# Attention and routed feed-forward on one core: the result turned by 32x32 squares on VectorE and a DMA through DRAM in place of TensorE transposes

### What does this kernel compute?

```python
x = x + xattn(layernorm(x), ctx)                      # per batch: q, k, v projections, softmax, 128 wide
h = layernorm(x)
scores = where(rank < sampled_k, softmax(h @ router_w.T), 0)
for e in range(8):
    g, u = h @ gate_w[e].T, h @ up_w[e].T             # (.., 336)
    out = out + scores[..., e:e+1] * ((silu(g) * u) @ down_w[e].T)
x = x + out                                           # (64, 128, 128)
```

### What was edited?

For blocks 0 to 14 the scaled copy of ScalarE and the transposes of TensorE are gone. VectorE reads `y_bank` in tile 2 and writes `y_sb` with every square of 32x32 turned by itself; the sync queue writes the squares' rows of 32 values to a DRAM tensor in four DMAs, waits for them, and reads the result back with tokens on the partitions. The addition in tile 17 takes that copy from SBUF and applies the scale. Block 15 goes the old way. The waits of TensorE on `out_ready` that kept the transposes' bank apart are dropped or replaced by waits on `ptt_ready`.

```diff
+    y_kept = nc.dram_tensor("y_kept", (NT, P), F32, kind="Internal").ap()
...
+            def move_result(n):
+                sp.wait_ge(y_ready, n + 1)
+                for i in range(4):
+                    sp.dma_start(y_kept.rearrange("(j r) (i c) -> i r j c", r=32, i=4)[i],
+                                 y_sb[32 * i:32 * (i + 1), :].rearrange("r (j c) -> r j c", c=32))\
+                        .then_inc(y_moved, 16)
+                sp.wait_ge(y_moved, 64 * (n + 1))
+                sp.dma_start(y_tok[:].rearrange("p (b d) -> p b d", b=BB), y_kept.rearrange("(b p) d -> p b d", b=BB))\
+                    .then_inc(y_in, 16)
...
                     load_x(3, 1)
+                if is_block(t - 1) and not is_last(t - 1):
+                    move_result(t - 1)
                 if is_block(t + 3):
                     load_xt(t + 3)
...
-                    pe.wait_ge(ptt_ready, 3)
                 wait(pe, kt_ready, upto(n + 1))
-                wait(pe, out_ready, n - 2)
+                wait(pe, ptt_ready, n + 1)
...
                 elif dst is x1 and not is_early(n):
-                    wait(pe, out_ready, n - 3)
...
-                    if j == 15 and is_block(t - 1):
+                    if j == 15 and is_block(t - 1) and is_last(t - 1):
                         result_transposes(t - 1)
...
             def result_copy(n):
                 act.wait_ge(down_done, TILES * (n + 1))
-                wait(act, yt_done, n)
...
+                act.wait_ge(y_moved, 64 * n)
                 af(y_sb[:], y_bank[:], ACT.Copy, scale=y_scale[:, 1:2]).then_inc(y_ready, 1)
...
-                    if j == 3 and is_block(t - 1):
+                    if j == 3 and is_block(t - 1) and is_last(t - 1):
                         result_copy(t - 1)
...
+            def result_squares(n):
+                dve.wait_ge(down_done, TILES * (n + 1))
+                wait(dve, y_moved, 64 * n)
+                v.transpose(y_sb[:], y_bank[:]).then_inc(y_ready, 1)
+
             def result(n, par):
-                dve.wait_ge(yt_done, n + 1)
                 if not isinstance(n, int) or n >= 2:
                     dve.wait_ge(stored[par], 8 * (n - par))
+                if not is_last(n):
+                    dve.wait_ge(y_in, 16 * (n + 1))
+                    v.scalar_tensor_tensor(out_sb[par][:], y_tok[:].rearrange("p (b d) -> p b d", b=BB),
+                                           y_scale[:, 1:2], x2_all[:, n, :, :], ALU.mult, ALU.add)\
+                        .then_inc(out_ready, 1)
+                    return
+                dve.wait_ge(yt_done, 1)
                 v.tensor_tensor(out_sb[par][:], x1[:].rearrange("p (b d) -> p b d", b=BB), x2_all[:, n, :, :],
                                 ALU.add).then_inc(out_ready, 1)
...
                 if is_tile(TILES * t + j):
                     hidden(t, j)
...
+                    if j == LAG - 1 and is_block(t - 1) and not is_last(t - 1):
+                        result_squares(t - 1)
                     if is_tile(TILES * t + j - 1):
                         if j >= 1:
                             low(t, j - 1)
```

More of the change, by code:

```diff
@@ L192, in program @@
         hid_lo = [sb(f"hid_lo{k}", [P, NT], F16) for k in range(HRING)]
-        y_sb = sb("y_sb", [P, NT])
+        y_sb, y_tok = sb("y_sb", [P, NT]), sb("y_tok", [P, NT])
         out_sb = [sb(f"out_sb{k}", [P, BB, P]) for k in range(2)]
@@ L240, in program @@
         y_ready, yt_done, out_ready = sem("y_ready"), sem("yt_done"), sem("out_ready")
+        y_moved, y_in = sem("y_moved"), sem("y_in")
         stored = [sem(f"stored{k}") for k in range(2)]
@@ L266, in begun, with is_last @@
             return isinstance(t, int) and t == 0 and j < early
+        def is_last(n):
+            return isinstance(n, int) and n == BLOCKS - 1
         def is_early(n):
@@ L826, in result_copy @@
                 act.wait_ge(down_done, TILES * (n + 1))
-                wait(act, yt_done, n)
-                if isinstance(n, int) and n == 0:
-                    act.wait_ge(y_scale_ready, 1)
+                act.wait_ge(y_moved, 64 * n)
                 af(y_sb[:], y_bank[:], ACT.Copy, scale=y_scale[:, 1:2]).then_inc(y_ready, 1)
```

### What did one profiled run look like?

How to read it: one execution, slowest core, us unless ns; L and a number is a source line. 1 busy time by engine, 2 the same in 40 slices (tenths; PEclk the granted TensorE clock), 3 DMA queues, 4 the chain that set the end, 5 groups by cost and what they waited for, 6 DMA issues and landing times.

```text
span 767.8 us, 13807 instructions
## 1 busy us (share of the span) xinstructions
PE 753.3 (98%) x3771; PEld 375.5 (49%) x3771; DVE 620.0 (81%) x1365; ACT 566.3 (74%) x1002; POOL 574.1 (75%) x618
## 2 busy tenths in 40 slices
PE   8998999999999999999999999999999999999997
PEld 4544454444445445454544545445454544544443
DVE  6889788887878888787887978888787887878775
ACT  5988777777777776777767777776777767777654
POOL 2687978879696877969688696877969687686763
PEclk9999999999999999999999999999999999999999
DMA  9110201202030121202112030121202101010100
GB/s 345 49 34 15 48 22 35 50 14 56 15 83 15 41 57 27 55 14 67 27 26 64 5 81 14 41 54 26 55 14 67 29 15 29 1 41 1 29 1 27
DMA packets 58429, 32.44 MB, mean 42 GB/s; under 512 B 34960, under 2 KB 53520, under 8 KB 58384
## 3 DMA queue, kind: packets, MB, share of 16 engines
q1 hardware_dynamic: 58096, 31.43, 15.8%
q10 hardware_dynamic: 288, 0.48, 0.2%
HBM read 20.07 MB, written 4.22 MB: 32 GB/s over the span
## 4 chain that ended last, share of the span: by engine, by line
PE 83%; issue 5%; POOL 5%; DVE 3%; ACT 3%; DMA 1%; SPq 0%; POOLq 0%; DVEq 0%; ACTq 0%
PE bank L536 25%; PE bank L538 25%; PE bank L537 25%; POOL weighted L1072 3%; PE bank L424 2%; PE bank L446 1%; PE bank L435 1%; PE bank L532 1%; PE bank L519 1%; PE bank L491 1%; ACT silu L842 1%; DVE hid_lo L1390 1%; DVE bank L1384 1%; PE bank L510 1%; PE bank L504 1%
## 5 line engine op out<-in xcount | busy, mean ns | idle before, releaser
L1072 POOL TENSOR_TENSOR weighted<-silu,score_bc 128x512 f32<-128x512 f32 x336 | 428.3, 1285 | 136.3 <-ACT silu L842 131.4
L1384 DVE SCALAR_TENSOR_TENSOR bank<-bank,h_scale,weighted 128x512 f32<-128x512 f32 x336 | 252.8, 752 | 100.1 <-PE bank L538 85.9
L836 ACT ACTIVATE hid_hi<-bank 128x512 f16<-128x512 f32 x336 | 200.3, 596 | 154.2 <-DVE bank L1384 153.2
L842 ACT ACTIVATE silu<-bank,silu_scale 128x512 f32<-128x512 f32 x336 | 230.2, 685 | 22.1 <-PE bank L538 17.2
L1390 DVE TENSOR_TENSOR hid_lo<-bank,hid_hi 128x512 f16<-128x512 f32 x336 | 228.1, 679 | 13.4 <-ACT hid_hi L836 13.3
L536 PE MATMUL bank<-xn_lo,up_hi 128*128 128x512 f16 x336 | 127.4, 379 | 2.2 <-DVE hid_lo L1390 2.0
L536 PE MATMUL bank<-xn_lo,gate_hi 128*128 128x512 f16 x336 | 127.5, 380 | 1.3 <-ACT silu L842 1.3
L536 PE MATMUL bank<-hid_lo,down_hi 128*128 128x512 f16 x336 | 127.4, 379 | 0.5 <-DVE down_lo L1194 0.2
L537 PE MATMUL bank<-hid_hi,down_lo 128*128 128x512 f16 x336 | 127.3, 379 | 0.0
L538 PE MATMUL bank<-hid_hi,down_hi 128*128 128x512 f16 x336 | 127.3, 379 | 0.0
L538 PE MATMUL bank<-xn_hi,up_hi 128*128 128x512 f16 x336 | 127.3, 379 | 0.0
(11 more groups left out here) (186 smaller groups left out, 794.9 us busy)
## 6 DMA issues: line engine op xcount, KB each, us to landing
x_in<-in_x SPq DMA_DIRECT2D x16, 256.0 KB, 2.8
out<-out_sb SPq DMA_DIRECT2D x16, 256.0 KB, 2.4
xt_in<-in_x_t SPq DMA_DIRECT2D x14, 256.0 KB, 2.5
row_bc<-row_kept SPq DMA_DIRECT2D x14, 256.0 KB, 3.9
ctx_in<-in_ctx_t SPq DMA_DIRECT2D x14, 240.0 KB, 2.7
raw_gate<-in_gate_t SPq DMA_DIRECT2D x3, 448.0 KB, 6.2
raw_up<-in_up_t SPq DMA_DIRECT2D x3, 448.0 KB, 8.0
raw_down<-in_down_t SPq DMA_DIRECT2D x3, 448.0 KB, 9.9
```

What stands on the lines that cost most here:

```text
L836: af(hid_hi[j % HRING][:], up_bank[j % U_BANKS][:], ACT.Copy).then_inc(hid_hi_ready, 1)
L842: af(silu[j % RING][:], gate_bank[(par + j) % G_BANKS][:], ACT.Silu, scale=silu_scale[:])\
L1072: g.tensor_tensor(weighted[j % RING][:], silu[j % RING][:], score_bc[par][:], ALU.mult)\
L1384: v.scalar_tensor_tensor(up_bank[j % U_BANKS][:], up_bank[j % U_BANKS][:], h_scale[:], weighted[j % RING][:], ALU.mult, ALU.mult).then_inc ...
```

### How long did it take before?

| what | value |
|---|---|
| measured time, median of 3 | 769.77 us (769.73 to 769.97) |
| the profiled execution | 769.73 us, span 767.8 us, granted TensorE clock 1.000 of full speed |
| busy in the span | PE 98%, VectorE 81%, GpSimd 75%, ScalarE 74% |
| VectorE, all instructions | 620.0 us |
| chain that ended last | PE 83%, issue 5%, POOL 5%, DVE 3%, ACT 3%, DMA 1% |
| one turn in the middle: `y_sb` copied (L830) | at 408.4 us, and in the next turn at 454.4 us |
| the turn of 454.4: result added (L1377) | at 487.26 us |
| DMA packets under 512 B | 34,960 of 58,429 |

### What was expected?

TensorE, 98% busy, was taken to bound the kernel; removing four transposes a turn saves 15 x 0.44 = 6.6 us, with the additions beside that path: 769.8 - 6.6 = 763.2 us, range 762.0 to 767.0 us.

### Did it help?

The kernel needs nearly the same time, 0.48% less.

The changed kernel takes 766.59 us (median of 5, 765.75 to 767.36) against 769.96 us before. The ratio is 0.9952, with a 95% interval of 0.9941 to 0.9963. That is faster by 3.4 us and inside the range given, but only about half of the 6.6 us forecast.

A forecast was written before the change was run, and what follows sets the result against it.

The forecast's parts named there:

- TensorE bounds the kernel, and its transposes cost 0.44 us a turn: TensorE's stream: 98% busy, matmuls start to start; four transposes listed at 0.60 us hold it 0.44 us each turn.
- As long as no other engine falls behind: Condition on the whole turn: what leaves TensorE's stream shortens the turn by its pitch, 15 x 0.44 = 6.6 us.
- The turned squares and the freeing of the PSUM bank: VectorE, tile 2: squares take 0.66 us each and free `y_bank` about 0.3 us ahead of the first down product.
- The way to a slower kernel that was feared: Squares take about 1.6 us, first down product waits about 0.65 us in 15 turns: 773 us; chance of slower 0.09.
- The addition stays about as long: VectorE, tile 17: the addition's length hardly changes; VectorE's 620 us grow by some 10 us in all.
- The way through DRAM has time to spare: Sync queue: store and reload have 33 us, 454.4 to 487.26; small packets hardly that slow, next loads for next turn.
- The transposes of turn 15 were counted in full: Transposes gone for 15 of 16 blocks at 0.44 us each; block 15 goes the old way, tail keeps its length.

### Why was the prediction right in direction and only half right in size?

A gain of 6.6 us was forecast, and 3.4 us came. That the measured time lies inside the range of 762.0 to 767.0 us is partly luck: no term of the prediction gave the upper end.

**TensorE bounds the kernel, and its transposes cost 0.44 us a turn: right.** The transposes' listed 0.60 us hid a pitch of 0.44. Turns 5 to 11 went from 46.04 to 45.60 us each, exactly that.

**"As long as no other engine falls behind" was taken as met: this is the step that failed.** The prediction counted 15 x 0.44 = 6.6 us as if all showed, because TensorE waited almost nowhere before. A wait that doesn't exist yet says nothing of how near it is. In turn 3 the transfer that TensorE waits for now was ready only 0.8 us before it was needed. The main cause of the shortfall is that TensorE now waits, in a few turns, for the DMA transpose of the next block's low half (`xn_lo`) ahead of the router product: 3.2 us more than before in the traced execution, 1.85 of them in turn 3. With 14 x 0.44 us saved and 0.11 us in turn 15, that leaves 3.1 us, against 3.0 us between the spans of the traced executions and 3.4 us between the medians. Three things make that half late:

- *A fetch of TensorE's own code.* With fewer TensorE instructions ahead of it, a fetch of 16,384 bytes moved from 176.03 us to 182.04 us, on top of the transpose, which then landed in 4.7 us in place of 3.0. In all eight traces the six transposes with such a fetch inside landed in 4.4 to 4.8 us. Leaving out the transposes alone, with nothing in their place, showed the same landing (4.6 us) and gained 5.3 us, not 6.6. With 28 more matmuls of fewer columns at the start, the fetch lay elsewhere, the landing was 2.9 us and the step to the router product fell from 2.16 to 0.39 us (0.31 without a pause); in a variant where the fetch fell into turn 4, the pause came in turn 4. That holds for the traced executions alone: the median with the moved fetch was 766.7 us, no lower than the changed kernel's 766.6, with three of six executions at 767.5 to 767.8 us that weren't traced. The Trainium skill (Runtime: NRT & Kernel Launch, Instruction fetch mechanics) says that the sequencer refills its code in blocks of 16 KiB, 256 instructions, through a DMA queue of its own; the packets of 16,384 bytes on the instruction queue q8 agree: in the changed kernel they come 20 to 32 us apart while TensorE runs straight code, and none comes between 300 and 598 us, where its turns are a loop. It also says (DMA: Bandwidth & Descriptors, Why a DMA increments its semaphore by 16 and not by 1) that the up to 16 engines of a DMA finish independently and that it counts as landed only when all have; the row of single 256-byte packets behind the fetch, with the transposes left out alone, agrees, while the variant with the fetch in turn 4 has no such row.
- *GpSimd, which is late against the tiles.* It works almost without a gap (0.3 us idle) from tile 17 of a turn to tile 3 of the next, and makes the low half in that stretch. It doesn't get faster when TensorE does, and the new addition slowed one of its products from 1.27 to 1.78 us. So `xn_lo` is issued 1.58 us ahead of the turn's first down product instead of 2.44 in a middle turn, and 0.64 us instead of 1.58 in turn 3. With the addition's first input taken from PSUM (the output then lacks the feed-forward part) the product was back at 1.28 us and the lead at 2.09 us, the pauses outside turn 1 came to 1.6 us instead of 2.8, and the time to 765.5 us. The Trainium skill (SBUF — State Buffer, Who interferes with whom) says that a VectorE instruction with two SBUF inputs contends with a GpSimd instruction that reads SBUF, and one with at most one such input, outside the two-port modes, doesn't; these three durations agree.
- *The result's packets*, issued right behind `xn_lo`. With them issued after the next row's loads, the pauses outside turn 1 were 1.9 us instead of 2.8. The time was 765.9 us, not clear of the spread of the executions. These parts overlap, since slack given by one hides another: with both edits the kernel took 764.6 us.

**The turned squares and the freeing of the PSUM bank: right.** Forecast 0.66 us, measured 0.71 us. They end 0.28 us before the first down product, which doesn't wait. The way to a slower kernel that was feared, squares of 1.6 us (a length that no row gave), didn't come about.

**"The addition stays about as long": right in most turns, and the wrong thing to look at.** It went from 0.65 to 0.71 us in 13 of the 15 turns; in turn 14 it took 1.6 us, which cost nothing (the turn took 42.04 us, against 42.03 us with the transposes left out alone). What the forecast left out is that both inputs lie in SBUF now and hold up GpSimd beside it.

**The way through DRAM has time to spare: right for its own reader, incomplete for the others.** 64 KB land in 2.0 us and the reload in 2.7 us, against 33 us allowed. But the packets are under way together with the half that TensorE needs soonest.

**The transposes of turn 15 were counted in full: wrong by 0.3 us.** Turn 15 gained 0.11 us in place of 0.44; leaving out the transposes alone gave 0.43 us there. The trace shows where the rest went: the 0.44 us are saved at tile 15 as in the other turns, and then VectorE's product of tile 19 begins 30.6 us after the turn's first down product, against 30.3 us with the transposes left out alone, though its inputs end at the same offsets in both. The last down products wait for what follows from it. Why VectorE begins late there isn't shown.

### What carries over to other kernels?

Price a removal from the bounding engine by its pitch, and then look for the transfer or the engine with the least lead over it: the time saved is taken from every such lead. An addition moved from PSUM to two SBUF inputs can slow GpSimd beside it, and a bulk of small packets right behind the transfer that is needed soonest can add to its wait. Where one turn of many is slow and its siblings aren't, look in the DMA records for a fetch of code that lies on the transfer waited for.

### What did the runs show that wasn't expected?

- One fetch of 16,384 bytes of code is a single packet of 0.9 to 1.5 us, and a DMA transpose that had one inside landed in 4.4 to 4.8 us instead of about 3.0. An edit of TensorE's instructions alone moved the fetches off it and onto another.
- Fetches moved by more than was estimated: 28 more matmuls and weight loads at the start moved one by 10 us where 5 were expected.
- A VectorE transpose of 32x32 squares, 128x512 float32 from PSUM to SBUF, took 0.71 us, as long as a plain pass of that size.
- Two traced executions had a turn 0 that was 1.2 us longer, with a granted clock of 0.83 to 0.85 of full speed on average between 70 and 80 us (a stretch of 3.4 us from 69.7 or 69.9 us on was granted at 1.2 GHz, the rest at 2.4 GHz), behind a stretch in which TensorE was busy 77% (7.73 of 10 us); other kernels' executions with the same stretch (7.72 to 7.74 us) kept the full clock. What decides between them isn't shown.
